# A padded copy moved to ScalarE, a norm's sums moved to VectorE, and a tile table moved into the expert tiles

**Profiler page.** One profiled execution on the slowest core, in us unless ns is written; L12 is line 12 of the kernel. 1 busy time (PEld: TensorE's weight loads), 2 busy tenths in 40 slices (PEclk: granted clock), 3 DMA queues, 4 the chain that ended last, 5 costly groups with the idle time before them and its releaser, 6 DMA issues.

```text
span 415.9 us, 12071 instructions
## 1 busy us (share of the span) xinstructions
PE 355.2 (85%) x4049; PEld 271.9 (65%) x4049; DVE 304.1 (73%) x1111; ACT 268.6 (65%) x794; POOL 212.0 (51%) x343
## 2 busy tenths in 40 slices
PE   2979776846979999974699999978999999968997
PEld 0534233414746676652699999847888888756887
DVE  5399999895327999888664445378998888885852
ACT  2599999895335556542378887547878787673430
POOL 4775678401004556888777000368887783532200
PEclk9988899795869999996699999989999999996999
DMA  7974739600000000101343332111111010000011
GB/s 223 348 215 149 227 116 351 275 1 0 15 2 6 6 6 10 36 30 37 103 139 91 96 92 65 44 28 40 28 28 28 15 29 2 3 2 2 1 52 50
DMA packets 36362, 31.10 MB, mean 75 GB/s; under 512 B 3536, under 2 KB 33744, under 8 KB 35664
## 3 DMA queue, kind: packets, MB, share of 16 engines
q1 hardware_dynamic: 33680, 25.11, 19.1%
q0 software_dynamic: 2048, 4.20, 3.5%
q10 hardware_dynamic: 576, 1.05, 0.7%
HBM read 15.08 MB, written 15.27 MB: 73 GB/s over the span
## 4 chain that ended last, share of the span: by engine, by line
PE 53%; DVE 20%; issue 9%; POOL 8%; ACT 5%; DMA 2%; POOLq 0%; DVEq 0%; SPq 0%; ACTq 0%
PE psum L1742 9%; DVE scored L1050 5%; DVE scored L1063 5%; PE psum L1532 4%; PE psum L1753 4%; PE psum L1767 4%; PE psum L1692 4%; POOL by_expert L937 3%; ACT wa L641 3%; PE psum L1880 3%; PE psum L1790 2%; PE psum L1572 2%; PE psum L1675 2%; PE psum L1806 2%; PE psum L1843 2%
## 5 line engine op out<-in xcount | busy, mean ns | idle before, releaser
L641 ACT ACTIVATE wa<-psum,scored 128x120 f32<-128x120 f32 x256 | 70.0, 447 | 2.5 <-DVE scored L1050 2.5
L977 POOL DMA_INDIRECT c_area<-by_expert,rows_at x32 | 31.4, 981 | 49.5 <-DMA by_expert<-c_area 38.1
L676 ACT ACTIVATE work<-psum 120x1024 f32<-120x1024 f32 x32 | 31.0, 1022 | 26.9 <-PE psum L1680 26.9
L1063 DVE BATCH_NORM_STATS2 scored<-wa 128x6 f32<-128x240 f32 x128 | 43.2, 400 | 2.9 <-issue 1.7
L1742 PE MATMUL psum<-c_area,work 128*128 128x128 f32 x312 | 42.7, 281 | 0.0
L1050 DVE TENSOR_REDUCE scored<-psum 128x8 f32<-128x960 f32 x32 | 36.5, 1141 | 8.3 <-PE psum L1572 8.3
L1572 PE MATMUL psum<-wa,qT 64*128 64x480 f32 x128 | 40.6, 714 | 2.3 <-ACT wa L641 2.3
L851 POOL TENSOR_TENSOR wa<-kT,first 128x960 f32<-128x960 f32 x16 | 28.7, 1792 | 23.2 <-PE psum L1572 23.2
L1742 PEld LDWEIGHTS psum<-c_area,work 128*128 128x128 f32 x312 | 39.1, 197 | 0.0
L1391 DVE TENSOR_TENSOR c_area<-psum,c_area 128x256 f32<-128x256 f32 x39 | 16.6, 425 | 28.2 <-ACT c_area L737 25.1
L937 POOL DMA_INDIRECT by_expert<-scored,rows_at x32 | 31.9, 997 | 8.8 <-issue 8.8
(11 more groups left out here) (265 smaller groups left out, 952.1 us busy)
## 6 DMA issues: line engine op xcount, KB each, us to landing
by_expert<-work SPq DMA_DIRECT2D x12, 768.0 KB, 7.5
c_area<-by_expert SPq DMA_DIRECT2D x39, 64.0 KB, 1.9
by_expert<-c_area SPq DMA_DIRECT2D x39, 64.0 KB, 1.7
upT<-in_up_dram SPq DMA_DIRECT2D x1, 2048.0 KB, 12.9
work<-in_heads_dram SPq DMA_DIRECT2D x1, 1536.0 KB, 8.7
late<-in_late_dram SPq DMA_DIRECT2D x1, 1098.0 KB, 9.3
x<-in_x_dram ACTq DMA_DIRECT2D x4, 256.0 KB, 5.4
ctxS<-in_ctx_classes_dram SPq DMA_DIRECT2D x1, 1024.0 KB, 9.0
```

Of the source, the lines that this page charges most:

```text
L641: e = nc.scalar.activation(prob[:, z, head, :], psum[:, score_bank(b, half) + h // 4, (h % 4) * LK:(h % 4 + 1) * LK], ACT.Exp, bias=rowneg ...
L676: nc.scalar.activation(probT[:, z, half * HALF0:(half + 1) * HALF0, :].rearrange("p h q -> p (h q)"), psum[0:LK, 2 * half:2 * half + 2, :] ...
L977: nc.gpsimd.indirect_dma_start(y_rows[:, r, j, :], None, by_expert[:, :], bass.IndirectOffsetOnAxis(rows_at[:, i:i + 1], 0)).then_inc(ld_y ...
L1063: s = nc.vector.bn_stats(bnout[:, bass.ds(b * HALF0 + h // 2, 1), :].rearrange("p a s -> p (a s)"), prob[:, z, h:h + 2, :].rearrange("p h ...
```

**Old kernel.**

| what | value |
|---|---|
| time, median of 3 runs | 418.76 us (416.99 to 419.91) |
| profiled execution, its own time | 417.74 us |
| profiled execution, span | 415.9 us |
| mean granted TensorE clock | 0.926 |
| busy: TensorE, VectorE, ScalarE, GpSimd | 355.2, 304.1, 268.6, 212.0 us |

**Computes.**

```python
x = x + L0_xattn(layernorm(x), ctx, ctx, ...)   # 16 heads of 8, a temperature per head from statistics of the scores
x = x + L0_ffn(layernorm(x), ...)               # RMS norm, top 2 of 8 experts, silu-gated
x = x + L1_xattn(layernorm(x), ctx, ctx, ...)   # 8 heads, dilated windows
x = x + L1_ffn(layernorm(x), ...)               # softmax router, top 2 of 8, gelu

# L0_ffn
xn = rms_norm(x, norm_scale)
scores_topk, idx = jax.lax.top_k(xn @ w_router.T, 2)
weights = softmax(scores_topk)
up = moe_linear(xn, idx, w_up); u, gate = split(up)
out = x + sum(moe_linear(u * silu(gate), idx, w_down) * weights)
```

**Change tried.** The padded copy of a sequence's values goes from GpSimd (its first stage, lag 0) to ScalarE (lag 1, between the second exponential and the eviction). GpSimd's product with the variance and its addition become one VectorE operation at the end of the statistics, after the attention's normalisation; GpSimd keeps the power. The semaphore counts follow: two steps of VectorE for each sequence, one of GpSimd. The second tile table's five pieces go from steps 19 to 21 of pass b to tiles 0 to 4, and the third's from tiles 1 to 5 to tiles 5 to 9.

```diff
@@ -583,8 +583,7 @@
         RAMP, EARLY_PAIRS = 2, 2
         PICK_AT = {BATCH * (r + 1) - 1 + LOGITS_B: r for r in range(BATCHES)}
         TABLE_PIECES = 5
-        PIECES_AT = {15: ((0, 0),), 16: ((0, 1), (0, 2)), 17: ((0, 3),), 18: ((0, 4),),
-                     19: ((1, 0), (1, 1)), 20: ((1, 2), (1, 3)), 21: ((1, 4),)}
+        PIECES_AT = {15: ((0, 0),), 16: ((0, 1), (0, 2)), 17: ((0, 3),), 18: ((0, 4),)}
         SCATTERS = {BATCH + LOGITS_B + 1 + i: range(2 * i, 2 * i + 2) for i in range((BATCHES - 1) * BATCH)}
 
         def after(first, stage):
@@ -704,6 +703,14 @@
                         nc.scalar.copy(of["xnT"][:, z, :], turned_at(ph, b)).then_inc(s["ev"], 1)
                 return run
 
+            def b_stage(b, z):
+                reused(act, b_od, b)
+                if b == 0:
+                    act.wait_ge(consts_set, 6)
+                nc.scalar.copy(
+                    vpad[:, z].rearrange("p g (i c) -> p g i c", c=40)[:, :, :, 0:DK0],
+                    v0[:, b, :].rearrange("p (g i j) -> p g i j", g=4, j=DK0)).then_inc(b_v, 1)
+
             def b_logits(b, z):
                 act.wait_ge(tails["b"]["lg"], b + 1)
                 nc.scalar.copy(lg[:, b, :], scored_at("b", b)).then_inc(b_lk, 1)
@@ -717,7 +724,7 @@
                 elif step == NB + 1:
                     nc.scalar.activation(table_out[:, 2:3], eps[:, 1:2], ACT.Silu)
 
-            software_pipeline(act, [(6, b_logits), (1, b_softmax(0)), (1, b_softmax(1)), (5, tail_evict("b")),
+            software_pipeline(act, [(6, b_logits), (1, b_softmax(0)), (1, b_softmax(1)), (1, b_stage), (5, tail_evict("b")),
                                     (7, lambda b, z: b_halves(b + 7))], peel=NB)
 
             staged = {}
@@ -882,15 +889,9 @@
                 s = tails[ph]
 
                 def run(b, z):
-                    pool.wait_ge(s["ag"], b + 1)
+                    pool.wait_ge(s["ag"], (b + 1) * (2 if ph == "b" else 1))
                     if ph == "b":
                         reused(pool, s["xr"], b)
-                        nc.gpsimd.tensor_tensor(of["rstd"][:, z, 0:2], of["mv"][:, z, 1:2].to_broadcast([P, 2]), both[:, 0, :],
-                                                ALU.mult).then_inc(s["pool"], 1)
-                        pool.wait_ge(s["pool"], b * 3 + 1)
-                        nc.gpsimd.tensor_tensor(of["rstd"][:, z, 2:4], of["rstd"][:, z, 0:2], both[:, 1, :], ALU.add
-                                                ).then_inc(s["pool"], 1)
-                        pool.wait_ge(s["pool"], b * 3 + 2)
                         nc.gpsimd.tensor_tensor(of["rstd"][:, z, 0:2], of["rstd"][:, z, 2:4], half_power.to_broadcast([P, 2]),
                                                 ALU.pow).then_inc(s["pool"], 1)
                         return
@@ -916,12 +917,6 @@
                 if b == 0:
                     pool.wait_ge(l1_dve, 1)
                 nc.gpsimd.tensor_tensor(x[:, b, :], x[:, b, :], bias_rows[:, 1, :], ALU.add).then_inc(b_xb, 1)
-
-            def b_stage(b, z):
-                reused(pool, b_od, b)
-                nc.gpsimd.tensor_copy(
-                    vpad[:, z].rearrange("p g (i c) -> p g i c", c=40)[:, :, :, 0:DK0],
-                    v0[:, b, :].rearrange("p (g i j) -> p g i j", g=4, j=DK0)).then_inc(b_v, 1)
 
             pool.wait_ge(a_s, 2 * NB)
             pool.wait_ge(a_bn, 2 * NB)
@@ -941,7 +936,7 @@
                 for i in SCATTERS.get(b + 7, ()):
                     scatter(i)
 
-            software_pipeline(pool, [(0, b_stage), (3, tail_rstd("b")), (1, b_add_bias), (7, b_scatter)], peel=NB)
+            software_pipeline(pool, [(3, tail_rstd("b")), (1, b_add_bias), (7, b_scatter)], peel=NB)
             for i in range(SLOTS * (BATCHES - 1), SLOTS * BATCHES):
                 scatter(i)
             pool.wait_ge(k_exp, 1)
@@ -1139,13 +1134,13 @@
 
                 def run(b, z, count=None):
 
-                    stats_wait(b, (ready, b + 1 if count is None else count), (s["ag"], b - 1))
+                    stats_wait(b, (ready, b + 1 if count is None else count), (s["ag"], (b - 1) * (2 if ph == "b" else 1)))
                     nc.vector.bn_stats(of["bn6"][:, z, :], x[:, b, :]).then_inc(s["bn"], 1)
                 return run
 
             def tail_aggr(ph):
                 of = buffers[ph]
-                s, stats_wait, pool_per = tails[ph], carrier(), 3 if ph == "b" else 2
+                s, stats_wait, pool_per = tails[ph], carrier(), 1 if ph == "b" else 2
 
                 def run(b, z):
 
@@ -1153,9 +1148,14 @@
                     nc.vector.bn_aggr(of["mv"][:, z, :], of["bn6"][:, z, :]).then_inc(s["ag"], 1)
                 return run
 
+            def b_variance(b, z):
+                dve.wait_ge(tails["b"]["ag"], 2 * b + 1)
+                nc.vector.scalar_tensor_tensor(out=rstd[:, z, 2:4], in0=both[:, 0, :], scalar=mv[:, z, 1:2], in1=both[:, 1, :],
+                                               op0=ALU.mult, op1=ALU.add).then_inc(tails["b"]["ag"], 1)
+
             def tail_norm(ph):
                 of = buffers[ph]
-                s, pool_per, at = tails[ph], *((3, 0) if ph == "b" else (2, 1))
+                s, pool_per, at = tails[ph], *((1, 0) if ph == "b" else (2, 1))
 
                 def run(b, z):
                     dve.wait_ge(s["pool"], (b + 1) * pool_per)
@@ -1306,7 +1306,7 @@
 
             software_pipeline(dve, [(0, b_expand), (3, b_residual), (3, tail_stats("b", b_x1)), (4, tail_norm("b")),
                                     (4, tail_rms), (2, b_recip),
-                                    (3, tail_aggr("b")), (2, b_norm), (0, b_constants), (LOGITS_B, b_highest),
+                                    (3, tail_aggr("b")), (2, b_norm), (3, b_variance), (0, b_constants), (LOGITS_B, b_highest),
                                     (7, lambda b, z: b_route(b + 7))], peel=NB)
 
             r_done, r_after = counted(r_dve)
@@ -1373,8 +1373,8 @@
                                         own[:, at, :].unsqueeze(2).to_broadcast([P, SEQS, LQ]), ALU.mult).then_inc(e_gm, 1)
 
             def ct_route(n):
-                if n - 1 in range(TABLE_PIECES):
-                    tile_table(len(PHASES) - 1, n - 1)
+                if n in range(2 * TABLE_PIECES):
+                    tile_table(1 + n // TABLE_PIECES, n % TABLE_PIECES)
                 elif n == TILES - 4:
                     expert_weights()
 
```

**Forecast.** The TensorE-ScalarE ring paces undisturbed steps, GpSimd is slower from the first scatters. 0.3 us from TensorE, 1.2 and 0.45 won, 0.15 lost: 1.8 us faster, 416.9 us, between 414.2 and 419.6.

**After the run.** The edit saved 0.78% of the run time.

The kernel after the change takes 415.47 us (median of 9 runs, 414.82 to 416.92) against 418.76 us (416.99 to 420.34): a ratio of 0.9922, 95% interval 0.9903 to 0.9942, so 2.4 to 4.1 us faster. The profiled execution took 416.07 us, with a span of 414.3 us; the one of before 417.74 us, with 415.9 us. This pair shows 1.6 us of the 3.3, since the profiled execution of before lies 1.0 us under its median and the one after 0.6 us over its own.

A forecast was written before the change was run, and what follows sets the result against it.

The forecast's parts named there:

- the ring: Second pass's undisturbed steps: scores, exponentials, ScalarE's eviction, next logits set the pace, 3.97 us a step, with hardly any slack.
- The catch-up: Later steps of the second pass: GpSimd and VectorE catch up by an estimated 1.2 us.
- ScalarE's copy: Second pass's loop: the copy ahead of the eviction takes an estimated 0.28 us, making about 4.25 us a step.
- TensorE's part: Second pass's loop: early steps give up about 2 us, later ones win them back; nearly even, 0.3 us gained.
- The boundary: Start of expert tiles: VectorE evicts the first tile behind the second table; moving the table away frees 0.45 us.
- The tables beside the tiles: Expert tiles: table pieces lie beside ten tiles that TensorE paces; 0.15 us charged as lost.
- the copy and the sums together: Second pass: GpSimd loses padded copy and two small sums, 0.81 us of a step, letting it follow TensorE again.
- The strongest way to the slower side: Second pass: copy costs 0.45 us, GpSimd's relief comes too late; near 420.4 us. Slower by over 1%: 0.09.

**Why the prediction was right in direction and short in size.**

**Main cause.** The kernel got faster because GpSimd's two sums for the norm factors became one VectorE operation. With that alone it took 416.02 us against 419.17, a ratio of 0.9920 (0.9896 to 0.9943); the whole change has 0.9922 (0.9903 to 0.9942). The copy alone (419.03 us) and the table's move alone (419.07 us) each gave 0.999, with 1 inside the interval, and the whole change without the copy 0.9919.

**Where it lies.** The forecast said that GpSimd, from its first scatters on, is slower than the ring in which TensorE and ScalarE wait for each other (3.97 us a step), and that relieving it lets GpSimd and VectorE catch up at the end of pass b. That was right. Before, VectorE waited four times for GpSimd's power, its last operation for a sequence's norm factors, between 160 and 194 us (2.3 us); after, it waits not once, and GpSimd waits for VectorE five times. From the logits of the loop's sixteenth step to the last power it took 16.26 us and now takes 14.17. Counted from power to power, 2.43 of the 2.94 us that are won behind the ninth power lie between the ninth and the twelfth (15.25 us before, 12.82 after), that is, where the scatters begin, and 0.51 in the last four steps. The Trainium skill (GPSIMD Engine Reference, section 4.1, Engine selection) sends elementwise work to VectorE rather than GpSimd; the trace agrees for the pair, which held GpSimd 0.55 us on 128x2 values where the VectorE step lasts 0.21, though one such sum alone lasts 0.20 on GpSimd.

**The terms.** The catch-up was put at 1.2 us; between the first profiles it is 2.1. That is the mis-sized term. ScalarE's copy was put at 0.28 us a step; the ring lengthened by 0.19, as the eviction starts 0.19 us after the copy starts. TensorE's part was called nearly even, 0.3 us gained; it is 0.06 lost, though the loop's first logits came 0.24 later already. The boundary was put at 0.45 us won, as VectorE was said to come to the first tile behind the second table; its list there has the last routing steps as well, between the table and the tile (200.78 to 201.43). From last power to first tile evicted it is 7.83 to 7.54, so 0.29 won. The tables beside the tiles were put at 0.15 us lost; between the first profiles it is 0.97 (59.67 to 60.64), but kernels that leave the tables in place also range from 59.67 to 60.65, and the means of those with the second table beside the tiles and those without differ by only 0.37 (60.62 against 60.25). 0.06 lost, 2.09 and 0.29 won and 0.97 lost make 1.35 won; with 0.25 after the tiles that is the 1.6 us between the two spans. That this lies so near the forecast's 1.8 is luck: the larger catch-up and the larger loss beside the tiles nearly cancel, and the medians are 3.3 us apart. (418.76 less 1.8 is 416.96, given as 416.9.)

**The rest of the 3.3 us.** The first profile of the kernel before shows a quick loop and quick tiles for its kind. From first logits to last down-projection it took 126.18 us, its second profile 128.19; the whole change 124.59. Ahead of and behind that stretch the second was 1.7 us quicker, so their spans are only 0.3 us apart. In the second profile the granted clock was 0.50 from 184 to 186 us, and the two halves of the last output took 1.94 and 1.37 us instead of 1.08 and 1.06. Ahead of it TensorE had waited 1.5 us for VectorE in both executions, so that wait alone does not decide; after the change it is 0.44 us. The two kernels with the copy alone and the table alone, which also keep the sums on GpSimd, show the same fall (outputs of up to 1.95 us); the four with the sums on VectorE had clock 1.00 through the last output, which took 1.06 to 1.08 us a half. Half of full speed is the lower of the two levels, 1.2 of 2.4 GHz; the Trainium skill (TensorE: Matmul & The Clock Gate, What's actually happening) says that activity releases the throttle and idleness brings it back. The trace of the second profile agrees, with the fall between 183 and 184 us, at the end of the 1.5 us wait, and a clock of 1.00 again from 187 us; the first profile has the same wait without a fall. That the quicker end of the loop keeps the clock up is read from eight profiles; no run forced the clock, so it is not shown as a cause, and how often it falls is open. It can be only a part of the gain: the first profile of before has no such fall and is still 2.09 us slower from the sixteenth step's logits to the last power, and the mean granted clock of a whole execution has a median of 0.922 in the five with the sums alone and 0.921 in the 21 of before timed beside them, which took 3.15 us longer.

**What the prediction credited wrongly.** It counted the copy and the sums together, 0.81 us of a GpSimd step. Once the sums are gone GpSimd already waits for VectorE, and the copy's move only made that wait longer (3.5 us with the sums alone, 5.7 with the whole change). It also predicted a table gain of its own. Alone there is none in the time (419.07 us), though its profile has the shortest way from last power to first tile, 7.20 us against 7.83 and 8.34 in the two of before. With the sums moved, the stretch from last power to first tile is 9.41 us while the second table stands in pass b (8.66 with extra GpSimd work) and 7.55 when it stands beside the tiles; the medians, 416.02 and 415.45 us, are too close for their intervals to settle what is left of that.

**The strongest way to the slower side** was a ScalarE copy of 0.45 us and a GpSimd relief that comes too late, since VectorE gains an operation a step. The first is wrong by more than half. The second has the right limit: VectorE is the engine that now bounds these steps (18.7 of 20 us busy from 170 to 190).

**Still open.** Whether GpSimd's occupancy or the shorter chain from statistics to factors is what paid. Putting two idle products a step back on GpSimd, about 0.3 us where 0.55 had been removed, took 0.53 us of the 2.56 back between the ninth power and the last, and left the kernel at 416.57 us, ratio 0.9943. A load of the full size was not tried. In the three steps in which most was won, the sums had held GpSimd 0.54, 1.11 and 0.89 us, since the second sum lasted 0.76 and 0.54 us instead of 0.20 where it began while VectorE's 128x512 product ran; how much of the gain comes from such meetings was not separated either.

**What to carry to other kernels.**

Before adding up what is taken off a slow engine, ask which engine it will wait for next: here relief paid only until the roles in the waits turned round, and the further work taken off was worth nothing (415.47 us with the copy moved too, 415.45 without). Look at the drain of a software pipeline apart from its steady steps; here the steady steps got slower (3.97 to 4.16 us) and the gain lay behind them, from the first scatters on. And take two profiles of the kernel before when the effect sought is under 1%: their stretches can differ by more than that (126.18 and 128.19 us here).

**What was unexpected of the hardware.**

A ScalarE copy of 0.30 us between two other ScalarE operations cost only 0.19 us, as the next one starts before it ends. And in one and the same kernel, the same 32 matmuls of the last output took 1.08 us in one execution and 1.94 in another, at a granted clock of 1.00 and 0.50.

GpSimd's power lasted longer where it began while VectorE's 128x512 product was running. Timeline before, then after:

```profile
161.37 0.73 DVE L1116 SCALAR_TENSOR_TENSOR work<-qT,invtT,first 128x512 f32<-128x512 f32 x1
161.51 1.16 POOL L894 TENSOR_TENSOR rstd<-rstd,eps 128x2 f32<-128x2 f32 x1
```

```profile
162.42 0.71 POOL L895 TENSOR_TENSOR rstd<-rstd,eps 128x2 f32<-128x2 f32 x1 [3.51 <-DVE rstd L1153]
...
162.61 0.73 DVE L1111 SCALAR_TENSOR_TENSOR work<-qT,invtT,first 128x512 f32<-128x512 f32 x1
```

In all eight profiles the power in pass b took 1.05 to 1.30 us where it began 0.02 to 0.27 us behind the start of that product, and 0.71 to 0.77 us elsewhere. No run changed the product's place to test this.
